# Reordering the opening, the GpSimd queue and the filler matmuls of a gated cross-attention and routed-FFN kernel

**Profile.** The page is one execution under the profiler, slowest core; times in us unless marked ns, Lnnn a source line. Parts: engine busy times, 40 slices in busy tenths (PEclk is TensorE's granted clock), DMA queues, the critical chain, the costliest instruction groups (busy, mean ns, idle before and its releaser), DMA issues.

```text
span 120.7 us, 2793 instructions
## 1 busy us (share of the span) xinstructions
PE 97.6 (81%) x807; PEld 77.4 (64%) x808; DVE 60.8 (50%) x238; ACT 61.7 (51%) x200; POOL 44.6 (37%) x92
## 2 busy tenths in 40 slices
PE   4869996999997899999399898630499999999900
PEld 4847473544653546579189788520499999999900
DVE  6674875563699398389833667700513331210210
ACT  4286566887677367622435094430233646574700
POOL 5608000599889950500000007674000000336542
PEclk9995599999999999999955999999559999999995
DMA  1940000039950011020130001536022353551010
GB/s 19 254 116 14 0 3 7 4 102 377 377 198 0 0 37 55 0 87 0 65 112 5 0 0 43 174 98 204 5 91 74 101 164 105 153 154 50 23 43 22
DMA packets 8240, 10.07 MB, mean 83 GB/s; under 512 B 1593, under 2 KB 4897, under 8 KB 8225
## 3 DMA queue, kind: packets, MB, share of 16 engines
q1 hardware_dynamic: 7297, 8.31, 21.9%
q0 software_dynamic: 640, 1.57, 4.4%
q10 hardware_dynamic: 288, 0.00, 0.1%
HBM read 8.30 MB, written 1.57 MB: 82 GB/s over the span
## 4 chain that ended last, share of the span: by engine, by line
PE 43%; POOL 19%; issue 13%; DVE 10%; another core or an unknown queue 5%; ACT 3%; DMA 3%; POOLq 1%; ACTq 0%; DVEq 0%
PE bank L1256 13%; PE duo L1244 7%; PE bank L1244 5%; PE bank L1214 3%; DMA gate<-in_g_ffn_dram 3%; PE bank L976 3%; PE duo L1028 2%; PE bank L1115 2%; POOL rm L435 2%; POOL qm L359 2%; POOL vaug L348 2%; POOL km L358 2%; PE bank L1066 1%; POOL ek L364 1%
## 5 line engine op out<-in xcount | busy, mean ns | idle before, releaser
L512 ACT ACTIVATE dmat<-bank,atok 128x128 f32<-128x128 f32 x64 | 18.3, 370 | 7.9 <-PE bank L1046 6.4
L453 POOL DMA_INDIRECT out_dram<-xg,idx x8 | 7.9, 988 | 27.3 <-DVE xg L965 25.9
L1256 PE MATMUL bank<-w_sb,hT 128*128 (+1 forms) x120 | 17.5, 292 | 0.0
L608 ACT ACTIVATE hT<-duo,b1T 128x128 f32<-128x128 f32 x40 | 11.5, 368 | 11.6 <-PE duo L1244 8.0
L448 POOL DMA_INDIRECT xg<-payload,idx x8 | 8.3, 1041 | 24.4 <-DVE idx L913 22.3
L976 PE MATMUL bank<-identf 128*128 128x128 f32 x92 | 15.2, 333 | 1.6 <-POOL identf L313 1.6
L976 PEld LDWEIGHTS bank<-identf 128*128 128x128 f32 x92 | 14.3, 244 | 2.4 <-POOL identf L313 1.6
L1256 PEld LDWEIGHTS bank<-w_sb,hT 128*128 128x128 f32 x120 | 15.4, 201 | 0.2
L965 DVE SCALAR_TENSOR_TENSOR xg<-bank,msc,xg 128x128 f32 x15 | 5.3, 351 | 20.4 <-PE bank L1256 19.5
L704 DVE TENSOR_TENSOR ct<-duo,dmat 128x512 f32<-128x512 f32 x16 | 11.0, 690 | 8.1 <-PE duo L1028 4.0
L1244 PE MATMUL bank<-xsT,w1c 128*128 (+1 forms) x40 | 6.3, 308 | 6.7 <-DVE xsT L917 6.7
(11 more groups left out here) (245 smaller groups left out, 178.0 us busy)
## 6 DMA issues: line engine op xcount, KB each, us to landing
w1c<-in_L_ffn_w_dram SPq DMA_DIRECT2D x11, 256.0 KB, 2.6
w1p<-in_L_ffn_w_dram SPq DMA_DIRECT2D x1, 1024.0 KB, 11.2
payload<-pl SPq DMA_DIRECT2D x4, 256.0 KB, 2.1
x_sb<-in_x_dram SPq DMA_DIRECT2D x2, 256.0 KB, 4.4
c_sb<-in_ctx_dram SPq DMA_DIRECT2D x2, 256.0 KB, 5.1
xg<-payload,idx POOLq DMA_INDIRECT x8, 2.8
out_dram<-xg,idx POOLq DMA_INDIRECT x8
rm<-hat SPq DMA_DIRECT2D x6, 2.0 KB
```

The source lines that it names most:

```text
L453: pool.indirect_dma_start(out_rows, bass.IndirectOffsetOnAxis(ap=idx[:, g:g + 1], axis=0), xg[:, g, 0:D], None, bounds_check=B * S - 1, oo ...
L512: act.activation(dmat[:, u % 3, P * i:P * (i + 1)], bank[2 + u % 2][:, P * i:P * (i + 1)], ACT.Exp, bias=atok[:, n % 2, at:at + 1]).then_i ...
L608: act.activation(hT[:, q % 2, j, :], bank[q % 3][:, P * j:P * (j + 1)], ACT.Gelu_apprx_tanh, bias=b1T[:, bass.ds(e * FJ + j, 1)]).then_inc ...
L1256: t = pe.matmul(bank[4 + q % 2][:, 0:D], hT[:, q % 2, j, :], w2_sb[:, bass.ds(ep_q * FJ + D * j, D)], start=False, stop=(j == FJ - 1))
```

**Old kernel.**

- median of 3 runs: 122.46 us (122.06 to 123.24)
- the profiled execution's own time: 122.46 us
- its span: 120.7 us
- busy: PE, DVE, ACT, POOL: 97.6, 60.8, 61.7, 44.6 us
- chain that ended last, by engine: PE 43%, POOL 19%, issue 13%, DVE 10%, another core or an unknown queue 5%, ACT 3%, DMA 3%

**Computes.**

```python
def mlstm(q, k, v):                       # per batch; here k = v = context
    ifg = concat([q, k, v], -1)
    ig, fg = (ifg @ igate_w.T + igate_b).T, (ifg @ fgate_w.T + fgate_b).T
    cs = cumsum(log_sigmoid(fg), axis=1)
    log_D = where(tril, cs[:, :, None] - cs[:, None, :], -inf) + ig[:, None, :]
    m = max(log_D, axis=-1, keepdims=True)
    C = einsum('hsd,htd->hst', qh, kh) / sqrt(DH) * exp(log_D - m)
    norm = maximum(abs(C.sum(-1, keepdims=True)), exp(-m))
    h = einsum('hst,htd->hsd', C / (norm + 1e-6), vh)
    return layernorm(h) * ln_scale
x = x + tanh(g_xattn) * mlstm(layernorm(x), ctx, ctx)
t = layernorm(x)
p = softmax(t @ switch_w + switch_b);  e = argmax(p)
x = x + tanh(g_ffn) * max(p) * (gelu(t @ w1[e] + b1[e]) @ w2[e] + b2[e])
```

**Change tried.** SyncE issues the gate weights ahead of the context and takes over the loads of the two scalar gates; `switch_w` and `switch_b` go ahead of the wait for `hat`. VectorE first fills a zero bf16 tile, and TensorE's first fillers are 14 matmuls of 512 columns on it, in place of 9 float32 ones on the identity. The transposes of context and x alternate by halves; all of `xn` is made on VectorE, and the copies of kT on ScalarE. The gate matmuls that write bank 4 come both ahead of those that write bank 5. The masked keys and queries of batch 0 go from ScalarE to VectorE and those of batch 2 from VectorE to GpSimd. The tanh of the gates is worked out from an exponential and a reciprocal. GpSimd's constants and bias splits come ahead of its wait for `tk`. The first masks and scores come ahead of the wait for `hat`, `decay(1)` ahead of the `ewn` exponentials, whose transposes and copies follow later. `turn_back` uses transposes in place of float32 matmuls against the identity. The fillers ahead of the ranks go from 8 to 3.

```diff
             sp.dma_start(x_sb[:, 4:8, :], tok_v(x)[:, 4:8, :]).then_inc(x_in[1], 16)
-            sp.dma_start(c_sb[:, 0:4, :], tok_v(ctx_in)[:, 0:4, :]).then_inc(c_in[0], 16)
-            sp.dma_start(c_sb[:, 4:8, :], tok_v(ctx_in)[:, 4:8, :]).then_inc(c_in[1], 16)
-            sp.wait_ge(gwz, 2)
-
+            sp.wait_ge(gwz, 1)
             for base_row, w in ((0, igw), (32, fgw)):
                 sp.dma_start(gw_rows[base_row:base_row + 3 * H, :],
                              w.rearrange("(a h) d -> a h d", a=1).to_broadcast([3, H, 3 * D])).then_inc(gw_in, 16)
+            sp.dma_start(c_sb[:, 0:4, :], tok_v(ctx_in)[:, 0:4, :]).then_inc(c_in[0], 16)
+            sp.dma_start(c_sb[:, 4:8, :], tok_v(ctx_in)[:, 4:8, :]).then_inc(c_in[1], 16)
             sp.dma_start(gbias[:, 0:1], igb.rearrange("(a h o) -> a h o", a=1, o=1).to_broadcast([P // H, H, 1])).then_inc(gb_in, 16)
             sp.dma_start(gbias[:, 1:2], fgb.rearrange("(a h o) -> a h o", a=1, o=1).to_broadcast([P // H, H, 1])).then_inc(gb_in, 16)
+            sp.dma_start(gate[:, 0:1], g_x.rearrange("(a o) -> a o", o=1).to_broadcast([P, 1])).then_inc(gate_in, 16)
+            sp.dma_start(gate[:, 1:2], g_f.rearrange("(a o) -> a o", o=1).to_broadcast([P, 1])).then_inc(gate_in, 16)
             sp.dma_start(b1_rows[:, :], b1.rearrange("e (j p) -> (e j) p", p=P)).then_inc(b1_in, 16)
+            sp.wait_ge(gwz, 2)
             sp.dma_start(b2_rows[0:3 * E, :], b2.rearrange("(a e) d -> a e d", a=1).to_broadcast([3, E, D])).then_inc(b2_in, 16)
             sp.dma_start(lnsr[:, :], lns.rearrange("(a d) -> a d", a=1).to_broadcast([P, D])).then_inc(lns_in, 16)
+            sp.dma_start(sw_sb[:, :], sw).then_inc(sw_in, 16)
+            sp.dma_start(sbc[:, :], sb_.rearrange("(a h o) -> a h o", a=1, o=1).to_broadcast([P // E, E, 1])).then_inc(sw_in, 16)
             sp.wait_ge(hat_ok, 1)
             for b in range(1, B):
                 for c in range(2):
                     sp.dma_start(rm[P - 1:P, 2 * (b - 1) + c, :, :], hat[32 * b:32 * b + H, P * c:P * (c + 1)]).then_inc(rm_in[b], 16)
...
-            pool.wait_ge(xn_ok, 4)
+            pool.wait_ge(xn_ok, NT)
...
-            def late_masks():
-
-                here = slice(S * (B - 1), S * B)
+            def late_masks(b):
+
+                here = slice(S * b, S * (b + 1))
                 pool.wait_ge(mk_ok, 6)
-                pool.wait_ge(kT_ok, 1)
+                pool.wait_ge(kT_ok, 2)
                 pool.wait_ge(qT1_ok, 1)
                 for j in range(2):
-                    pool.tensor_scalar(km[:, j, here], kT[:, here], kmask[:, j:j + 1], None, ALU.mult).then_inc(km_ok[B - 1], 1)
-                    pool.tensor_scalar(qm[:, j, here], qT[:, here], qmask[:, j:j + 1], None, ALU.mult).then_inc(km_ok[B - 1], 1)
+                    pool.tensor_scalar(km[:, j, here], kT[:, here], kmask[:, j:j + 1], None, ALU.mult).then_inc(km_ok[b], 1)
+                    pool.tensor_scalar(qm[:, j, here], qT[:, here], qmask[:, j:j + 1], None, ALU.mult).then_inc(km_ok[b], 1)
...
+            values_of(1)
+            c(pool.iota(ci[:, :], [[1, P]], base=0, channel_multiplier=0))
+            c(pool.memset(upper[:, :], 1.0))
+            c(pool.memset(ones[:, :], 1.0))
+            numbers()
+            pool.wait_ge(pool_c, C_UP0)
+            c(pool.affine_select(out=upper[:, :], in_=upper[:, :], compare_op=ALU.is_gt, fill=0.0,
+                                 base=0, pattern=[[1, P]], channel_multiplier=-1))
+            biases()
             pool.wait_ge(tk_ok, 1)
             weighted(0)
             pool.wait_ge(mh_ok, 1)
             pool.tensor_tensor(delta[:, :], mh[:, :], am[:, 1, :], ALU.subtract).then_inc(delta_ok, 1)
-            c(pool.iota(ci[:, :], [[1, P]], base=0, channel_multiplier=0))
             weighted(1)
-            values_of(1)
-            late_masks()
-            constants()
-            biases()
-            for b in range(2, B):
-                weighted(b)
-            c(pool.memset(upper[:, :], 1.0))
-            pool.wait_ge(pool_c, C_UP0)
-            c(pool.affine_select(out=upper[:, :], in_=upper[:, :], compare_op=ALU.is_gt, fill=0.0,
-                                 base=0, pattern=[[1, P]], channel_multiplier=-1))
-            c(pool.memset(ones[:, :], 1.0))
+            late_masks(2)
+            weighted(2)
+            gain()
+            late_masks(3)
+            weighted(3)
...
-            act.dma_start(gate[:, 0:1], g_x.rearrange("(a o) -> a o", o=1).to_broadcast([P, 1])).then_inc(gate_in, 16)
-            act.dma_start(gate[:, 1:2], g_f.rearrange("(a o) -> a o", o=1).to_broadcast([P, 1])).then_inc(gate_in, 16)
-            act.wait_ge(gate_in, 32)
-            act.activation(tg[:, :], gate[:, :], ACT.Tanh).then_inc(tg_ok, 1)
             act.preload_act_table_set("natural_log_exp_and_others")
 
             def rstd_x(i):
@@ -468,25 +474,18 @@
                 act.wait_ge(lnv_ok, i + 1)
                 act.activation(rstd[:, half], lnv[:, half], ACT.Exp, scale=-0.5).then_inc(rstd_ok, 1)
 
+            def take_kT(i):
+                act.wait_ge(kT_ps, i + 1)
+                act.activation(kT[:, 512 * i:512 * (i + 1)], bank[i][:, :], ACT.Copy).then_inc(kT_ok, 1)
+
             rstd_x(0)
-            act.wait_ge(nb_ok, 1)
-            for n in range(4):
-                if n == 1:
-                    rstd_x(1)
-                act.activation(xn[:, n, :], x_sb[:, n, :], ACT.Identity, bias=nb[:, n:n + 1], scale=rstd[:, n:n + 1]).then_inc(xa_ok, 1)
+            rstd_x(1)
             act.wait_ge(gwT_ps, 1)
             act.activation(gwT[:, :, :].rearrange("p a g -> p (a g)"), bank[7][:, 0:P], ACT.Copy).then_inc(gwT_ok, 1)
+            take_kT(0)
             act.wait_ge(qT_ps, 1)
             act.activation(qT[:, 0:512], bank[2][:, :], ACT.Copy).then_inc(qT0_ok, 1)
-            act.wait_ge(kT_ps, 2)
-            act.activation(kT[:, 512:1024], bank[1][:, :], ACT.Copy).then_inc(kT_ok, 1)
-            act.wait_ge(mk_ok, 6)
-            act.wait_ge(qT0_ok, 1)
-            for j in range(2):
-                act.activation(qm[:, j, 0:S], qT[:, 0:S], ACT.Copy, scale=qmask[:, j:j + 1]).then_inc(km_ok[0], 1)
-            act.wait_ge(kT0_ok, 1)
-            for j in range(2):
-                act.activation(km[:, j, 0:S], kT[:, 0:S], ACT.Copy, scale=kmask[:, j:j + 1]).then_inc(km_ok[0], 1)
+            take_kT(1)
...
+            act.wait_ge(gate_in, 32)
+            act.activation(eg[:, :], gate[:, :], ACT.Exp, scale=2.0).then_inc(eg_ok, 1)
...
             decay(0)
+            decay(1)
...
+            dve.memset(fill[:, :], 0.0).then_inc(fill_ok, 1)
             dve.memset(gw_rows[:, :], 0.0).then_inc(gwz, 1)
...
-                if i == 1:
-                    dve.wait_ge(rstd_ok, 1)
-                    dve.scalar_tensor_tensor(out=nb[:, :], in0=mv[:, 0:4, 0], scalar=-1.0, in1=rstd[:, 0:4],
-                                             op0=ALU.mult, op1=ALU.mult).then_inc(nb_ok, 1)
                 for n in range(4 * i, 4 * i + 4):
                     dve.wait_ge(st_ok, n + 1)
                     dve.bn_aggr(mv[:, n, :], st[:, n, :]).then_inc(mv_ok, 1)
-            dve.wait_ge(rstd_ok, 2)
-            for n in range(4, NT):
+            for n in range(NT):
+                if n % 4 == 0:
+                    dve.wait_ge(rstd_ok, n // 4 + 1)
                 dve.tensor_scalar(xn[:, n, :], x_sb[:, n, :], mv[:, n, 0:1], rstd[:, n:n + 1],
                                   ALU.subtract, ALU.mult).then_inc(xn_ok, 1)
-            dve.wait_ge(kT_ps, 1)
-            dve.tensor_copy(kT[:, 0:512], bank[0][:, :]).then_inc(kT0_ok, 1)
             dve.wait_ge(qT_ps, 2)
             dve.tensor_copy(qT[:, 512:1024], bank[3][:, :]).then_inc(qT1_ok, 1)
-            dve.wait_ge(b1T_ps, 1)
-            dve.tensor_copy(b1T[:, :], bank[7][:, 192:192 + E * FJ]).then_inc(b1T_ok, 1)
-            dve.wait_ge(kT0_ok, 1)
-            dve.wait_ge(kT_ok, 1)
+            dve.wait_ge(kT_ok, 2)
             dve.wait_ge(qT0_ok, 1)
             dve.wait_ge(qT1_ok, 1)
             dve.wait_ge(mk_ok, 6)
-            for b in range(1, B - 1):
+            def masks(b):
                 here = slice(S * b, S * (b + 1))
                 for j in range(2):
                     dve.tensor_scalar(km[:, j, here], kT[:, here], kmask[:, j:j + 1], None, ALU.mult).then_inc(km_ok[b], 1)
                     dve.tensor_scalar(qm[:, j, here], qT[:, here], qmask[:, j:j + 1], None, ALU.mult).then_inc(km_ok[b], 1)
 
+            masks(0)
+
             dve.wait_ge(gb_in, 32)
             dve.wait_ge(gate_ps, 1)
             dve.wait_ge(fl_ok, 1)
             dve.tensor_scalar(fmin[:, :], bank[4][:, 0:S], gbias[:, 1:2], 0.0, ALU.add, ALU.min).then_inc(fmin_ok, 1)
+            dve.wait_ge(b1T_ps, 1)
+            dve.tensor_copy(b1T[:, :], bank[7][:, 192:192 + E * FJ]).then_inc(b1T_ok, 1)
+            masks(1)
...
+            dve.wait_ge(eg_ok, 1)
```

(96 more changed lines are left out.)

**Outcome.** New time over old: 0.938, so faster.

The changed kernel takes 0.938 times as long as the one before (95% interval 0.933 to 0.943): a median of 116.02 us over 12 runs (113.70 to 122.99) against 122.02 us (120.46 to 123.24). The ratio leaves out the executions that took over 1.5% more than the fastest of their kernel, so it is lower than the quotient of the two medians, 0.951. The same kernel gave 114.89 us against 121.99 us in a second measurement (ratio 0.942, 0.941 to 0.944).

A forecast was written before the change was run, and what follows sets the result against it. Up to the ranks the kernel was taken as bound by TensorE's queue, busy nearly throughout from 23 to 60 us. Four terms sum to 5.5 us, 5.2 counted for overlaps: 122.46 - 5.2 = 117.3 us, range 114.8 to 120.0.

The forecast's parts named there:

- the opening: Kernel start up to ScalarE's release at 14.78 us: reordering gains net 1.0 us, up to 3 if new fillers keep full clock.
- that sum of 5.5 us: Total of four terms: rank fillers, `turn_back`, GpSimd's queue and the opening; 5.2 us of it counted for overlaps.
- `masks(1)` ahead of the first scan: In the opening on VectorE: gives back some of the 0.9 us that reordering takes out of ScalarE's wait.
- Fillers ahead of the ranks: Before the rank matmuls at 66.48 us: three fillers for eight end near 64.4, 2.1 us gained, taken as 1.7.
- The transposes in `turn_back`: In TensorE's queue: four matmuls fall from 1.16 to about 0.75 us, three times in full, twice in half: 1.6 us.
- GpSimd's queue: TensorE's waits of 0.93 and 0.27 us: about 8 us of constants and biases move into idle time, gaining 1.2 us.
- The slower case: First fillers end sooner; half clock costs 3 us in opening, some 4 from ranks on: about 124 us; slower 0.04.
- the expert passes only shift: Behind the ranks: the expert passes move earlier, with no gain of their own counted.

**Why the prediction was right in direction but too small in size.**

**Main cause.** The change makes the kernel 6.2% faster (ratio 0.938, 0.933 to 0.943; about 122 to 114.5 us), and the largest single piece is TensorE's clock, in the opening and ahead of the ranks. The kernel before with only its first fillers replaced, nine float32 matmuls by 14 bf16 ones of 512 columns on a zero tile, took 118.44 us against 121.99 (ratio 0.973, 0.968 to 0.977): 3.5 us, where the whole change gives about 7.5. In the kernel before the granted clock was 0.52, that is half speed, from 9 to 16 us, behind a stretch from 5.7 to 9 us in which TensorE had gaps (busy 1.89 of 3.3 us); with the longer fillers it was 1.00. The gate matmuls took 1.07 us for sixteen records in place of 1.93. Half of the 3.5 us arises there, the other half 50 us later, where the half-clock stretch ahead of the ranks starts at 61.5 in place of 60 us and ends at 64.5 in place of 66.5 us; why it starts later relative to the work is open. Gaps alone do not decide the clock: with the context loads put back ahead of the gate weights TensorE stood idle from 5.97 to 7.75 us, and the clock stayed at 1.00.

The zero tile is one way to this clock and not the only one. In the changed kernel with the nine float32 fillers put back, the clock was 1.00 from 9 to 16 us too, and `fabs`, the first operation of ScalarE behind the gate matmuls, started at 10.63 us; there the reordered opening is enough. And the kernel before with the zero-tile fillers, the transposes and three fillers ahead of the ranks, but the old order, took 115.70 us against 121.67 (ratio 0.960, 0.943 to 0.977; by the medians 0.951), so the reorderings add little to these three.

The Trainium skill, "TensorE: Matmul & The Clock Gate", section "The HAM clock gate", says that the throttled clock is the default and that activity releases it. The traces agree: 14 fillers of 512 columns took 5.77 us, 0.41 us each, and a bf16 matmul of 512 columns later takes 0.22 us.

**The step that missed: the opening.** The forecast gave the opening a net gain of 1.0 us and named up to 3 as the case in which the fillers keep the full clock. The clock did stay full, and the forecast's sum had it at half. Against that sum of 5.5 us the profiles gained 2.4 us more in the opening, 1.8 more in the expert passes, for which it had nothing, and 1.0 more from the last product to `ohoff`, and 2.2 less in the sixteen steps, which together make the 8.6 us between their spans. The chain stood 4.54 us earlier at `fabs` (14.78 to 10.24), 3.62 at `hat`, the row that TensorE waits for ahead of the steps, and 3.45 at the first product of VectorE; in two other profiles with this opening it was 2.4 and 2.75 at the first product. Of the 4.54 us, 1.96 are what the zero-tile fillers alone gave in the kernel before, by the clock. The rest is order and arrival: with the context loads put back ahead of the gate weights `fabs` came 0.8 to 1.8 us later than in the three profiles of the changed opening, behind the idle stretch of TensorE named above. The first statistics of x start a microsecond sooner (3.97 against 5.00 us), with either order of the context. The forecast was right that `masks(1)` ahead of the first scan gives some back: `fabs` to scan grew from 1.47 to 2.42 us. It counted no gain from a later half clock ahead of the ranks, where the other half of the 3.5 us arose.

**Fillers ahead of the ranks: right in mechanism and near in size.** The forecast was 1.7 us for three fillers in place of eight. From `oh`, which the rank matmuls read, to `ohoff`, which comes of them, the stretch fell from 4.68 to 2.61 us; 1.27 of it came back when, on top of the zero fillers, the rank fillers went from 8 to 3 (and `turn_back` used transposes), and 0.80 with the zero fillers alone, by the clock.

**The transposes in `turn_back`: the right size, where nothing else waits.** The forecast was 1.6 us, from 0.4 us for each of three full ones and 0.2 for each of two halves. A full one did fall from 1.16 to 0.66 us. In the kernel before with zero fillers, transposes and fewer rank fillers the sixteen steps shortened by 0.67 us only, while TensorE's waits for GpSimd grew from 1.20 to 2.01 us: about half of the saving was spent waiting for the queue that this run had left in its old order. The two halves lie behind the last product, ahead of fillers and a wait for VectorE's `pl`; there the same run was only 0.18 us quicker from the last product to `oh` than with the zero fillers alone (12.02 to 11.84), so of this 0.4 us of the forecast at most half came.

**GpSimd's queue: two waits went, but the gain was lost again.** The forecast was 1.2 us, and TensorE's two waits for GpSimd, 0.93 and 0.27 us, did vanish from the trace. Yet the sixteen steps took 30.64 us against 30.83: transposes and queue together gave 0.2 us there, where 2.4 were forecast (2.8 less the two halves). Three things took the gain, and the forecast had none of them as a cost.

The largest is VectorE. The reordering lets three long copies of GpSimd, 2.14 us for the two of 127x1024 and 1.09 us for one of 128x1024, run while VectorE has operations with two inputs from SBUF: a pair of those took 1.68 us in place of 0.73, the next 1.56 in place of 0.75, and TensorE waited 1.32 us for the product behind them. From the eighth to the tenth product the kernel took 6.03 us in place of 4.27. Cutting each copy in four, with the same work, brought the pairs to 1.05 and 0.97 us and this stretch to 4.81.

The second is the clock: it was half from 35 to 38 us, right behind that wait. From the tenth product to the last the changed kernel took 11.29 us, against 10.73 and 10.74 in the two profiles without the dip, and 12.99 before. Without the dip this part gains 2.3 us, which is what two full transposes (1.0) and the two waits (1.2) come to.

The third is the queue itself. The constants and biases that now stand ahead of the weighted keys and queries keep GpSimd at work until 20.9 us, and TensorE waits 0.68 us for `qw` until 21.69. By this chain a still quicker opening would gain nothing, which was not tried. With the context first, 1.6 us later at the first product, this wait is absent and 0.87 of the 1.6 is left at the fourth. With the copies cut, the sixteen steps took 28.62 us, 2.0 less than in the changed kernel and 2.2 less than before.

The Trainium skill, "SBUF — State Buffer", section "SBUF: two separate sides", says that a VectorE instruction with two SBUF inputs and a GpSimd instruction that reads SBUF share a pair of ports as an exclusive lock: the one that starts first holds it for its whole length and the other is blocked. By that rule long copies cost more than the same work in pieces, and the traces agree, by the 1.68 and 1.05 us above; the product `ct`, with one input in PSUM, kept its 0.68 to 0.69 us beside the copies.

**The slower case** that the forecast named, half clock through the opening, ranks and first experts for about 124 us, did not come that way: the clock was 1.00 through every changed opening that was profiled. But executions at 121.9 and 123.0 us did occur, by a half clock in the sixteen steps: from 37.5 to 50.5 us in the one that was profiled, right behind waits of TensorE for VectorE of 1.33 and 0.91 us:

```profile
34.82 0.70 PE L1024 MATMUL duo<-qm,km 64*128 64x256 f32 x4 [1.33 <-DVE ct L709]
...
37.53 1.23 PE L1024 MATMUL duo<-qm,km 64*128 64x256 f32 x4 [0.91 <-DVE ct L709]
```

A like gap, 1.32 us, was followed by 3 us of half clock in one execution, and these by 13 us in another. With the context loads ahead of the gate weights the same two waits, 1.33 and 0.91 us beside uncut copies, were followed by no half clock at all. What decides between them was not found. Nor is it shown that cutting the copies prevents the dip: its profile has none, but one of its six executions still took 119.32 us. With the float32 fillers put back in the changed kernel, three of four executions took over 121 us, the profiled one at half clock from 37.5 to 57.5 us, against two of 17 of the changed kernel; that is too few to blame the fillers.

**What stays open.** The forecast said that the expert passes only shift. The profiles differ by 1.8 us behind `xsT`, the first copy of sorted rows, in passes that the change does not touch. Some 0.7 us is the half-clock stretch, which falls more into the wait for the gathers (from the third `xsT` copy to the fifth `xg` operation of VectorE it is 11.05 and 10.36 us). In the profile of before 1.41 us lies between the last matmul's modelled end and the last operation of VectorE, 0.15 us in the changed one and 0.21 with the zero fillers alone; nothing tried here explains that. The last 1.08 us, from the last product to `oh`, are 0.77 with the zero fillers alone, by the later half clock; and 0.18 more with the transposes and three rank fillers added; the rest was not traced.

**What to carry to other kernels.**

Read the granted clock beside every duration before costing a reordering: a row measured at half clock may take half as long once the change alters what runs ahead of it (here 1.93 us became 1.07). In the kernel before, a few cheap matmuls in the first seven microseconds were worth 3.5 us by themselves; try them before the reorderings. And when work moves within GpSimd's queue, look at what VectorE does at its new time: long copies beside operations with two inputs in SBUF are worth cutting, or moving beside operations with an input in PSUM.

**What the runs showed of the hardware that was not expected.**

- The granted clock of the page reads full in the first microseconds, but the work does not run so. Where 14 fillers of 512 columns took 5.77 us, each took 0.41 us; later a bf16 matmul of 512 columns (`below` times `rm`) takes 0.22 us on the chain of waits. Where the rate changes differs by execution: the same 14 fillers took 5.75, 5.77, 4.80, 4.72, 4.55 and 4.51 us.
- The half clock is not a property of the kernel alone: with the same instructions it covered 3 us in one execution and 13 us in another, and the time followed it (112.1 and 120.1 us of span). With the same waits of TensorE, 1.33 and 0.91 us, it came for 13 us in one profile and not at all in another.
- Two operations of VectorE with both inputs in SBUF, 0.73 us together, took 1.68 us beside copies of GpSimd of 1.07 us each, and 1.05 us beside copies of 0.38 us each.
